# Causal mask and two transposes moved in a fused two-layer attention kernel, with elastic slots and two-head units

## The chip, the cores and the metric

The kernel runs on one core of a Trainium2 chip. The time is device microseconds of that core for one execution; the figure to be predicted is the median of the runs of the changed kernel.

## The reference, cut to what matters

Two transformer layers on 2048 tokens of 128 channels. Layer 0 adds causal attention of 16 heads of 8 channels (rotary, RMS-normed queries and keys) and four passes of a top-1 mixture of 16 experts. Layer 1 adds causal attention with one shared key and value head, and a block with a second causal attention of 16 heads and a mixture of four experts. So softmax attention over 2048 tokens is computed for 3 x 16 heads:

```python
scores = jnp.einsum('bhtd,bhsd->bhts', q, k) / jnp.sqrt(jnp.float32(D))
scores = jnp.where(causal[None, None], -jnp.inf, scores)
att = jax.nn.softmax(scores, axis=-1)
y = jnp.einsum('bhts,bhsd->bhtd', att, v)
```

## The kernel before, in words

Heads go in groups of four (HG), 12 groups in all: groups 0 to 3 for layer 0, 4 to 11 for layer 1. Queries and keys of 8 channels are split into three bf16 parts each and packed to 64 rows a head, so two heads fill the 128 partitions. GpSimd packs them token-major (`qtok`, `ktok`, `pool_qk`), SP turns them by DMA transpose into `qT` and `kT` (`turn`).

Attention has two sides that run at the same time, on different groups.

- The maxima side (the "units"): for each of 16 row tiles t of 128 queries and each chunk kc of up to 512 keys (`COMBOS`, 40 a group), and each of four heads, TensorE computes scores into a PSUM bank (`scores`, L625, tile of 64 rows by 128 columns of the array) and VectorE takes the row maximum into `mpart`: L1077 for blocks below the diagonal, L1073 for those on it, which adds `mask_row` (zeros and a triangle of -1e30) in the same instruction. A diagonal block is 128, 256, 384 or 512 keys wide. `finish_max` reduces `mpart` to the negated maximum and splits it into two bf16 numbers (`mtok`). TensorE transposes them (`turn_max`, L578) into the bank `misc`, ScalarE copies them (L912, `read_max`), and SP writes them with four small DMAs (L378, `max_to`) into two rows of `qT`, so that the next matmul subtracts the maximum by itself.
- The output side (the "steps", 40 a group: chunk c of 512 queries, key tile j up to 4c+3): `scores_t` computes transposed scores into `st` (L599, mask on the diagonal by matmuls L603 and L606 with 64-row operands), ScalarE takes the exponential (L927), `weigh` multiplies by the values (L640, fp32, four heads side by side in column tiles of 32) into `oacc`, with a column of ones for the sum. At a chunk's end ScalarE copies `oacc` (L918), TensorE transposes it (`turn_out`, L586) into `misc`, and VectorE takes the reciprocal of the sums (L1049) and multiplies (L1052) into `y`.

The order is written out by hand as slots. Slot i holds one output step S and one combo M (four units); M leads by 40 slots in layer 0 (the first 40 slots are spread over the waits for scatter and gather DMAs of the expert layers, `WINDOWS`) and by 22 in layer 1, whose first 22 slots run beside the projection of its queries. So layer 0 ends with 40 slots of output steps alone, layer 1 with 22. In a slot TensorE issues: unit 0, `scores_t` of the next step (first half), unit 1, `scores_t` (second half), unit 2, `weigh` of this step, unit 3, then the turns if any. The banks `sq0`, `sq1` and, away from the turns, `misc` hold the units. `take_misc` makes TensorE wait for the last reader of `misc`. GpSimd works through its list in order: `pool_v` (values into `vpad`), `pool_qk` of the next group in one burst, and in layer 1 `heads_norm` for two groups (long instructions over all heads). SP takes its queue in order: maxima, turns, and the loads of other stages. VectorE clears the unused columns of `vpad` just ahead of layer 0's first `weigh` (L1297).

Of the kernel before, what the change touches and what calls it, by code (L numbers as in the profile page):

```python
# [29 lines left out]
P = 128  # L30
# [42 lines left out]
M_AT = {w: i for i, (_, w) in enumerate(SLOTS) if w}  # L73
ENDS = [(g, c) for g in range(3 * GL) for c in range(NCH)]
MAX_AT = {M_AT[g, CHUNK_END[c]] + 1: (g, c) for g, c in ENDS}
OUT_AT = {S_AT[g, CHUNK_END[c]]: (g, c) for g, c in ENDS}
TURN_AT = {S_AT[g - 2, CHUNK_START[-1] + 4 * c + 3]: (g, c) for g, c in ENDS if g in (2, 3) or g >= GL + 2}
# [3 lines left out]
SPARE = 2  # L81
MISC_SLOTS = {*MAX_AT, *(i + 2 for i in OUT_AT)}
UNIT_BANK, UNIT_BEFORE = [], []
_last = {0: -1, 1: -1, SPARE: -1}
for _i, (_, _m) in enumerate(SLOTS):
    for _h in range(HG if _m else 0):
        _clear = (_i not in MISC_SLOTS or _h <= 1) and _i - 1 not in MISC_SLOTS
        _b = min((b for b in _last if _clear or b != SPARE), key=lambda b: _last[b])
        UNIT_BANK.append(_b)
        UNIT_BEFORE.append(_last[_b])  # L90
        _last[_b] = len(UNIT_BANK) - 1
# [10 lines left out]

PROJECT_AT = {**{M_AT[3 * GL - 1, NSTEP - 1] + 2 + n: ("yTa", n) for n in range(4)},
              **{M_AT[3 * GL - 1, NSTEP - 1] + 8 + n: ("proja", n) for n in range(4)}}
NORM_AT = {S_AT[GL + n, 14]: n for n in range(2)}
# [11 lines left out]
def const_at():  # L117
    at, out = 0, {}
    for name, n in CONSTS.items():
        out[name] = (at, at + n)  # L120
        at += n
    return out, at

# [22 lines left out]
def build(nc, a, out):  # L146
    cat, ncon = const_at()
    with ExitStack() as ctx:
# [56 lines left out]
        qtok = part(NT * HG * OPR // 2).bitcast(BF16).rearrange("p (t h r) -> p t h r", h=HG, r=OPR)  # L205
        ktok = part(NT * HG * OPR // 2).bitcast(BF16).rearrange("p (t h r) -> p t h r", h=HG, r=OPR)
# [10 lines left out]
        mT = [part(256).bitcast(BF16) for _ in range(2)]  # L217
# [3 lines left out]
        vpad = [part(NT * HG * 32).rearrange("p (t h d) -> p t h d", h=HG, d=32) for _ in range(2)]  # L221
# [4 lines left out]
        oT = [part(512) for _ in range(2)]  # L226
        assert at[0] <= 25600
        hidden = [big[:, 27 * P + 1024 * i:27 * P + 1024 * i + 1024].rearrange("p (k t) -> p k t", k=2)
                  for i in range(2 * 6)]
        mask_row = sb("mask_row", [P, 512], BF16)  # L230


        masked = [consts[:, 128 + 256 * i:384 + 256 * i].bitcast(BF16) for i in range(2)]
        masked.append(sb("masked", [P, 512], BF16)[:, :])
        mpart = sb("mpart", [P, 2, 4, HG, NCH])
        negm = sb("negm", [P, 2, 4, HG])
        mtok = sb("mtok", [P, 2, 4, HG, 2], BF16)
        rec = sb("rec", [P, 2, 4, HG])
# [26 lines left out]
        sq = [ps("sq0", [P, 512]), ps("sq1", [P, 512])]  # L265
        misc = ps("misc", [P, 512])
        sq_ring = sq + [misc]
# [43 lines left out]
        negm_ready, mT_done, mT_read = sem("negm_ready"), sem("mT_done"), sem("mT_read")  # L311
        st_done, exp_done, pv_done = sem("st_done"), sem("exp_done"), sem("pv_done")
        o_read, oT_done, y_done = sem("o_read"), sem("oT_done"), sem("y_done")
# [35 lines left out]
        def turn(sp, g, c):  # L349

            for dst, src in ((kT, ktok), (qT, qtok)):
# [44 lines left out]
        def _(sp):  # L396
# [42 lines left out]
            for c in range(NCH):  # L439
                sp.wait_ge(turned[c], 32 * 3 * GL)  # L440
# [1067 lines left out]
```

## Time and profile before

| what | us |
|---|---|
| median of three runs | 1979.68 (1976.29 to 1982.07) |
| the profiled execution | 1988.24, span 1986.4 |
| expert layers of layer 0, with the maxima of group 0 in their waits | 0 to 557 |
| attention of layer 0 | 557 to 932 |
| projection, norm, keys and queries of layer 1, its first maxima | 932 to 1040 |
| attention of layer 1, both blocks | 1040 to 1854 |
| end: norm and mixture of four experts | 1854 to 1986 |
| TensorE, VectorE, ScalarE, GpSimd busy | 1664.4, 1382.8, 1082.6, 293.4 |

PE is TensorE's matmuls, PEld its weight loads, DVE VectorE, ACT ScalarE, POOL GpSimd, SPq SP's DMA queue. A TensorE instruction is drawn from its start to a modelled end, with its latency, so neighbours overlap and the distance between starts is the better measure of cost. The same holds for VectorE's instructions, which overlap by some 0.1 us. PEclk is the granted TensorE clock, as a part of 2.4 GHz. A wait is put down to the engine that ended it last.

### The profile page before, as it was taken

The numbers are of one execution on the slowest core, as the hardware profiler recorded it, in microseconds if no ns is written. First come the engines' busy times: TensorE is split into PE (matmuls) and PEld (weight loads), VectorE is DVE, ScalarE is ACT, GpSimd is POOL, SyncE is SP. The second block draws the span as 40 slices with busy tenths as digits, with TensorE's granted clock in tenths as the row PEclk, the third lists the DMA queues.
The fourth block names the chain that finished last, engine by engine and source line by source line (L and its number), as shares of the span: only waits on it lengthen the run. The fifth ranks groups of instructions, "written<-read, shape, count | busy, mean of one in ns | idle before, by whom it ended". The sixth has DMA issues, their size and how long they took to land.

```text
span 1986.4 us, 34821 instructions
## 1 busy us (share of the span) xinstructions
PE 1664.4 (84%) x12756; PEld 773.9 (39%) x12756; DVE 1382.8 (70%) x3656; ACT 1082.6 (54%) x1493; POOL 293.4 (15%) x330
## 2 busy tenths in 40 slices
PE   5762967868789999987488988999999999999798
PEld 3762934837522323222222232323232323233455
DVE  4534446364589898921679897989898989895322
ACT  2321411313257676787326766676767676777552
POOL 2134033043320200000211214202020200000000
PEclk9875966958889999999579998999999999999899
DMA  7221231212401011000220100101010201001000
GB/s 275 58 54 35 64 73 49 61 28 60 97 3 29 17 23 23 1 2 1 43 43 1 34 12 12 33 12 33 12 33 12 34 12 34 2 1 37 1 0 22
DMA packets 144582, 68.29 MB, mean 34 GB/s; under 512 B 107568, under 2 KB 140336, under 8 KB 143008
## 3 DMA queue, kind: packets, MB, share of 16 engines
q1 hardware_dynamic: 139808, 55.64, 12.1%
q0 software_dynamic: 4608, 10.43, 1.8%
q8 instruction: 105, 1.72, 0.4%
q14 instruction: 61, 0.50, 0.1%
HBM read 25.09 MB, written 15.40 MB: 20 GB/s over the span
## 4 chain that ended last, share of the span: by engine, by line
PE 62%; DVE 23%; issue 5%; POOL 4%; ACT 3%; DMA 2%; DVEq 0%; POOLq 0%; ACTq 0%
PE oacc L640 18%; PE sq L625 13%; DVE mpart L1077 12%; PE st L848 6%; PE sq L858 5%; PE st L599 4%; PE misc L625 4%; PE st L754 3%; POOL xs_dram L499 3%; DVE consts L1073 3%; ACT xT L927 2%; DVE masked L1073 2%; PE sq L764 1%; POOL xn L507 1%; PE misc L586 1%
## 5 line engine op out<-in xcount | busy, mean ns | idle before, releaser
L927 ACT ACTIVATE big<-st 128x1024 f32<-128x1024 f32 x480 | 430.7, 897 | 314.9 <-PE st L606 165.1
L625 PE MATMUL sq<-big 64*128 64x512 bf16 (+3 forms) x1422 | 501.5, 379 | 119.4 <-DVE mpart L1077 54.0
L1077 DVE TENSOR_REDUCE mpart<-sq 128x1 f32<-128x512 f32 x870 | 561.5, 684 | 47.0 <-PE sq L625 28.1
L640 PE MATMUL oacc<-big 128*32 128x512 f32 (+3 forms) x1920 | 449.2, 547 | 8.1 <-issue 7.1
L640 PE MATMUL oacc<-xT,big 128*32 128x512 f32 (+3 forms) x1920 | 449.2, 547 | 0.0
L927 ACT ACTIVATE xT<-st 128x1024 f32<-128x1024 f32 x480 | 429.2, 894 | 3.1 <-PE st L606 3.1
L599 PE MATMUL st<-big 64*128 64x512 bf16 (+3 forms) x1920 | 394.7, 355 | 18.3 <-ACT xT L927 11.5
L625 PEld LDWEIGHTS sq<-big 64*128 64x128 bf16 x1422 | 125.1, 94 | 577.6 <-DVE mpart L1077 361.6
L1073 DVE CUSTOM_DVE_ANT_0 consts<-sq,mask_row 128x256 bf16<-128x256 f32 (+3 forms) x552 | 256.0, 492 | 74.8 <-PE sq L625 66.1
L1077 DVE TENSOR_REDUCE mpart<-misc 128x1 f32<-128x512 f32 x282 | 192.8, 684 | 11.4 <-PE sq L625 11.3
L625 PE MATMUL misc<-big 64*128 64x512 bf16 (+3 forms) x498 | 186.2, 374 | 12.4 <-DVE mpart L1073 3.0
L988 ACT ACTIVATE y<-st 128x512 f32<-128x512 f32 x124 | 74.1, 597 | 168.6 <-PE st L848 168.6
L848 PE MATMUL st<-big,y 128*128 128x128 f32 x992 | 139.4, 286 | 1.8 <-DVE big L1277 1.6
L599 PEld LDWEIGHTS st<-big 64*128 64x128 bf16 x1920 | 107.1, 95 | 85.0 <-ACT big L927 40.0
L858 PE MATMUL sq<-big,y 128*128 x992 | 129.7, 275 | 0.0
L848 PEld LDWEIGHTS st<-big,y 128*128 128x128 f32 x992 | 128.3, 202 | 2.6 <-DVE big L1277 2.1
L479 POOL COPY big<-big 128x512 f32<-128x512 f32 x12 | 7.5, 633 | 816.0 <-PE oacc L640 609.2
L858 PEld LDWEIGHTS sq<-big,y 128*128 128x128 f32 x992 | 120.1, 192 | 0.0
L606 PE MATMUL st<-bcon 64*128 64x128 bf16 x768 | 117.4, 220 | 0.0
L1073 DVE CUSTOM_DVE_ANT_0 masked<-misc,mask_row 128x128 bf16<-128x128 f32 (+3 forms) x216 | 102.7, 475 | 17.5 <-PE misc L625 10.8
L640 PEld LDWEIGHTS oacc<-big 128*32 128x32 f32 x1920 | 70.0, 108 | 109.0 <-issue 87.3
L1275 DVE COPY y<-big 128x512 f32 x124 | 54.2, 437 | 81.7 <-PE st L848 76.2
(200 smaller groups left out, 1724.5 us busy)
## 6 DMA issues: line engine op xcount, KB each, us to landing
big<-in_w SPq DMA_DIRECT2D x8, 1024.0 KB, 14.0
y<-xs_dram SPq DMA_DIRECT2D x28, 256.0 KB, 3.1
ys_dram<-big SPq DMA_DIRECT2D x28, 256.0 KB, 2.4
big<-big SPq DMA_DIRECT2D x192, 2.0 KB
xs_dram<-big POOLq DMA_DIRECT2D x1, 1984.0 KB, 13.6
big<-in_moe_w SPq DMA_DIRECT2D x1, 1728.0 KB, 7.0
big<-big SPq DMA_TRANSPOSE x96, 3.2
x<-in_x SPq DMA_DIRECT2D x1, 1024.0 KB, 5.4
```

Source lines behind the costliest of these rows:

```text
L499: pool.indirect_dma_start(xs_dram, bass.IndirectOffsetOnAxis(ap=slot[:, t:t + 1], axis=0), xn[:, t, :], None).then_inc(scattered, 16)
L599: m = pe.matmul(st[a_][:, b, off:512], kT[gpar][rows[b], j, a_, :], qT[gpar][rows[b], 4 * c + off // P:4 * c + 4, a_, :], start=True, stop ...
L606: m = pe.matmul(st[a_][:, b, off:off + 128], eye64[rows[b], 0:128], mask64[rows[b], 0:128], start=False, stop=True)
L625: pe.matmul(o[:, 0:n], qT[gpar][rows, t, h // 2, :], kT[gpar][rows, 4 * kc:4 * kc + n // P, h // 2, :], start=True, stop=True).then_inc(sq ...
L640: m = pe.matmul(oacc[32 * h:32 * h + 32, off:512], vpad[gpar][:, j, h, :], probs[s % 2][h // 2][:, h % 2, off:512], start=(j == 0), stop=( ...
L754: m = pe.matmul(banks[n % 4], block_w(blk), rhs, start=(k == 0), stop=(k == ki - 1))
L848: m = pe.matmul(banks[2 + i % 2][:, tok(k)], w1s[:, i % 2, tok(k)], xsT[:, i % 2, :], start=True, stop=True)
L858: m = pe.matmul(sq[i % 2][:, 0:C], hT[:, i % 3, tok(k)], w2[:, bass.ds(e * FF + k * C, C)], start=(k == 0), stop=(k == KF - 1))
L927: act.activation(probs[s % 2][a_][:, :, off:512], st[a_][:, :, off:512], ACT.Exp)\
L988: act.activation(hT[:, s % 3, :], banks[2 + s % 2], ACT.Silu).then_inc(silu_done, 1)
L1073: dve.tensor_tensor_reduce(masked[UNIT_BANK[u]][:, 0:n], unit[:, 0:n], mask_row[:, 512 - n:512], 1.0, -3.0e38, ALU.add, ALU.max, accum_out ...
L1077: dve.tensor_reduce(m, unit[:, 0:n], AX.X, ALU.max).then_inc(max_done, 1)
```

## The change

- The mask of diagonal units moves to TensorE: `scores` adds, for each head of a diagonal block, a matmul of the 128 x 128 identity (`identb`) with `mask_qk` into the last 128 columns. VectorE takes a plain maximum.
- Row tiles whose diagonal block has 128 or 256 columns take heads (0, 2) and (1, 3) together: two blocks in one bank, one VectorE instruction with two results. A group has 144 units instead of 160.
- The maxima go by DMA: VectorE writes the two bf16 parts into `qtok`, and SP transposes the four row tiles of `qtok` into `qT` again (one DMA transpose a chunk). `turn_max`, `read_max` and the four small DMAs go. `qtok` has two buffers.
- The outputs go by DMA: GpSimd separates the two 16-bit halves of `oT` (`out_split`), SP transposes them (`out_turn`), GpSimd joins them (`out_merge`), VectorE takes the reciprocal, GpSimd multiplies (`out_scale`). These stand 1, 1, 4, 7 and 8 slots after the step. `misc` becomes a third bank of the units, used in turn.
- Slots are elastic: units are spread over the steps by a weight for VectorE's work (`vector_share`) against one for the output side (`tensor_share`), from the lead on up to the last 22 steps of a layer. Nine empty slots close each layer.
- GpSimd's work is cut up: packing in six parts on steps 22, 24, ... 32, `heads_norm` in nine parts. The transposes of `kT` and `qT` stand on the last four steps of a group instead of steps 27, 31, 35, 39.
- `vpad` has 9 columns a head instead of 32, so it isn't cleared; `weigh` loads 9 columns. One matmul writes all of `oacc` ahead of layer 0.

```diff
+def heads_of(t, kc):
+    return [(0, 2), (1, 3)] if kc == t // 4 and t % 4 < 2 else [(h,) for h in range(HG)]
+UNITS = [(t, kc, heads) for t, kc in COMBOS for heads in heads_of(t, kc)]
...
+def vector_share(u):
+    g, i, t, kc, heads = unit(u)
+    return 0.07 + len(heads) * min(512, (t + 1) * P - 512 * kc) / 960 + 0.19 * (i in END_UNIT)
+def tensor_share(s):
+    c, j = STEPS[s]
+    return 0.3 + 1.5 * (1 - max(0, j - 4 * c) / 4)
...
+    rate = sum(map(vector_share, range(at, end))) / sum(tensor_share(s) for _, s in seq[:len(seq) - TAIL])
+    for i, (g, s) in enumerate(seq):
+        owed += rate * tensor_share(s)
+        lo = at
+        while at < end and (owed >= vector_share(at) / 2 or i == len(seq) - TAIL):
+            owed -= vector_share(at)
+            at += 1
+        slots.append(((g, s), range(lo, at)))
...
         def max_to(sp, g, c):
-            sp.wait_ge(mT_read, 4 * g + c + 1)
-            for h in range(HG):
-                row = 64 * (h % 2) + MROW
-                sp.dma_start(qT[g % 2][row:row + 2, 4 * c:4 * c + 4, h // 2, :],
-                             mT[c % 2][2 * h:2 * h + 2, :].rearrange("e (t k) -> e t k", k=P))\
-                  .then_inc(m_loaded[c], 16)
+            sp.wait_ge(negm_ready, 4 * g + c + 1)
+            sp.dma_start_transpose(qT[g % 2][:, 4 * c:4 * c + 4, :, :].rearrange("p t a k -> p (t a) k"),
+                                   qtok[g % 2][:, 4 * c:4 * c + 4, :, :].rearrange("p t h r -> p (t h r)"))\
+              .then_inc(m_loaded[c], 16)
...
+        def out_turn(sp, g, c):
+            sp.wait_ge(split_done, 4 * g + c + 1)
+            need(sp, merge_done, 4 * g + c)
+            sp.dma_start_transpose(turned_o.rearrange("p (n k) -> p n k", k=P), halved).then_inc(o_turned, 16)
...
+        def out_split(pool, g, c):
+            k = 4 * g + c
+            pool.wait_ge(o_read, k + 1)
+            need(pool, o_turned, 16 * k)
+            pool.tensor_copy(halved.rearrange("p (e q) -> p e q", e=2),
+                             oT[c % 2].bitcast(U16).rearrange("p (q e) -> p e q", e=2)).then_inc(split_done, 1)
+        def out_merge(pool, g, c):
+            k = 4 * g + c
+            pool.wait_ge(o_turned, 16 * (k + 1))
+            need(pool, y_done, k - 3)
+            pool.tensor_copy(whole[c].rearrange("p n d -> p (n d)").bitcast(U16).rearrange(
+                                 "p (n d e) -> p n d e", d=D + 1, e=2),
+                             turned_o.rearrange("p (e n d) -> p n d e", e=2, d=32)[:, :, 0:D + 1, :])\
+                .then_inc(merge_done, 1)
+        def out_scale(pool, g, c):
+            k = 4 * g + c
+            pool.wait_ge(recip_done, k + 1)
+            pool.tensor_tensor(y[:, 4 * c:4 * c + 4, kqv_at(g), :].rearrange("p t (h d) -> p t h d", d=D),
+                               whole[c][:, :, 0:D].rearrange("p (t h) d -> p t h d", h=HG),
+                               rec[:, c, :].rearrange("p (t h) -> p t h", h=HG).unsqueeze(3)
+                               .to_broadcast([P, 4, HG, D]), ALU.mult).then_inc(y_done, 1)
...
-            def scores(g, s, h):
+            def scores(u):
-                pe.matmul(o[:, 0:n], qT[gpar][rows, t, h // 2, :], kT[gpar][rows, 4 * kc:4 * kc + n // P, h // 2, :],
-                          start=True, stop=True).then_inc(sq_done, 1)
+                need(pe, max_done, u - 2)
+                nh = len(heads)
+                o = sq[u % 3][:, 0:nh * n].rearrange("p (h k) -> p h k", h=nh)
+                for k, h in enumerate(heads):
+                    rows = slice(64 * (h % 2), 64 * (h % 2) + 64)
+                    m = pe.matmul(o[:, k, :], qT[gpar][rows, t, h // 2, :],
+                                  kT[gpar][rows, 4 * kc:4 * kc + n // P, h // 2, :], start=True, stop=kc < c)
+                    if kc == c:
+                        m = pe.matmul(o[:, k, n - P:n], identb, mask_qk, start=False, stop=True)
+                m.then_inc(sq_done, 1)
...
             for i in range(lo, hi):
-                S, M = SLOTS[i]
+                S, us = SLOTS[i]
+                parts = split_units(us)
+                for u in parts[0]:
+                    scores(u)
                 for a_ in range(2):
                     if ahead:
                         scores_t(*ahead, a_)
+                    for u in parts[1 + a_]:
+                        scores(u)
                 if S:
                     weigh(*S)
+                for u in parts[3]:
+                    scores(u)
-                if i in MAX_AT:
-                    turn_max(*MAX_AT[i])
-                if i - 2 in OUT_AT:
-                    turn_out(*OUT_AT[i - 2])
```

## Rows read from the trace of the kernel before

**Rows 1.** Page, part 1: busy time, share, instructions of each engine.

```profile
PE 1664.4 (84%) x12756; PEld 773.9 (39%) x12756; DVE 1382.8 (70%) x3656; ACT 1082.6 (54%) x1493; POOL 293.4 (15%) x330
```

**Rows 2.** Windows by stage: start:end, us, busy (count) per engine, PEclk, DMA, GB/s.

```profile
557.00:932.00 375.00, 347.12 (x3015) 107.74 (x3016) 279.76 (x741) 279.19 (x347) 17.15 (x23) 0.99 0.07 13
...
1080.00:1854.00 774.00, 711.29 (x6011) 234.90 (x6011) 659.70 (x1739) 544.39 (x670) 98.56 (x114) 0.98 0.11 20
```

**Rows 3.** Timeline, ScalarE, copies of oacc: start, us, engine, line, operation.

```profile
1146.08 0.61 ACT L918 ACTIVATE big<-oacc 128x512 f32<-128x512 f32 x1
...
1259.48 0.61 ACT L918 ACTIVATE big<-oacc 128x512 f32<-128x512 f32 x1
...
1461.89 0.61 ACT L918 ACTIVATE big<-oacc 128x512 f32<-128x512 f32 x1
...
1562.62 0.60 ACT L918 ACTIVATE big<-oacc 128x512 f32<-128x512 f32 x1
```

**Rows 4.** Windows, a steady stretch with maxima and one without.

```profile
1602.00:1703.00 101.00, 94.48 (x808) 30.86 (x800) 91.33 (x249) 71.91 (x90) 0.61 (x1) 1.00 0.12 22
...
847.00:932.00 85.00, 74.07 (x739) 24.35 (x732) 12.10 (x48) 73.73 (x96) 0.00 (x0) 1.00 0.01 1
```

**Rows 5.** Timeline, VectorE, masked reduces of 384 columns, then plain reduces.

```profile
1562.15 0.55 DVE L1073 CUSTOM_DVE_ANT_0 masked<-misc,mask_row 128x384 bf16<-128x384 f32 x1
...
1562.63 0.55 DVE L1073 CUSTOM_DVE_ANT_0 consts<-sq,mask_row 128x384 bf16<-128x384 f32 x1
...
1576.87 1.88 DVE L1077 TENSOR_REDUCE mpart<-sq 128x1 f32<-128x512 f32 x3
```

**Rows 6.** Timeline, TensorE, first matmuls of four weigh steps.

```profile
1504.38 0.62 PE L640 MATMUL oacc<-big 128*32 128x512 f32 x2
...
1506.34 0.62 PE L640 MATMUL oacc<-big 128*32 128x512 f32 x2
...
1508.44 0.62 PE L640 MATMUL oacc<-big 128*32 128x512 f32 x2
...
1511.86 0.62 PE L640 MATMUL oacc<-big 128*32 128x512 f32 x2
```

**Rows 7.** Timeline, TensorE, unit, transposes of the maxima, unit.

```profile
1409.17 0.39 PE L625 MATMUL sq<-big 64*128 64x512 bf16 x1 [0.39 <-DVE mpart L1073]
1409.49 0.39 PE L578 MATMUL misc<-bcon,mtok 128*8 128x128 bf16 x4
1409.81 0.33 PE L625 MATMUL sq<-big 64*128 64x384 bf16 x1
```

**Rows 8.** DMA transposes: issue on SP (ns min/median/max); page: median us to landing.

```profile
L352 SPq DMA_TRANSPOSE big<-big x96: 1232/1339/2382, 256.2 to 1662.2; - x96
...
big<-big SPq DMA_TRANSPOSE x96, 3.2
```

**Rows 9.** Lines by form, GpSimd: out<-in, forms, count, busy us, mean ns, idle before.

```profile
L459 POOL CAST big<-big 128x512 bf16<-128x512 f32 x120 | 70.8, 618 | 25.8 <-DMA big<-big 22.3 <-POOL big L545 0.3
...
L462 POOL TENSOR_TENSOR big<-big 128x512 f32<-128x512 f32 x40 | 48.2, 1206 | 3.2
```

**Rows 10.** The line of VectorE's cast in the maxima: duration ns min/median/max.

```profile
L1040 DVE CAST mtok<-negm x48: 178/179/2793, 271.5 to 1811.3; 128x16 bf16<-128x16 f32 x48
```

**Rows 11.** Chain of work at the start of layer 0: start, us, what.

```profile
550.81 6.71 issue
557.52 1.93 PE oacc L640 x8
```

**Rows 12.** Timeline, VectorE, clearing vpad, first of two.

```profile
551.97 1.28 DVE L1297 MEMSET big<- 128x1472 f32 x1 [0.37 <-DVE xn L1291]
```

**Rows 13.** Windows, inside a gather of the expert layers.

```profile
396.00:406.00 10.00, 5.07 (x12) 1.35 (x12) 5.48 (x12) 0.60 (x1) 7.56 (x8) 0.50 0.21 52
```

**Rows 14.** Chain of work at the end of layer 0.

```profile
928.42 0.60 ACT big L918
...
930.47 0.67 PE st L695 x4
```

More of the change, by code:

```diff
@@ L122, in const_at, with split_units @@
     return out, at
+def split_units(us):
+    n = [(len(us) + 3 - k) // 4 for k in (2, 1, 3, 0)]
+    return [us[sum(n[:k]):sum(n[:k + 1])] for k in range(4)]
 def need(eng, sem, value):
@@ L216, in build @@
         rest = part(NT * HG * D).rearrange("p (t h d) -> p t h d", h=HG, d=D)
-        mT = [part(256).bitcast(BF16) for _ in range(2)]
+        qtok.append(packed())
         assert at[0] <= EXPERTS_AT
@@ L226, in build @@
         oT = [part(512) for _ in range(2)]
+        halved = part(512).bitcast(U16)
+        turned_o = part(512).bitcast(U16)
+        whole = [part(4 * HG * (D + 1)).rearrange("p (n d) -> p n d", d=D + 1) for _ in range(NCH)]
         assert at[0] <= 25600
@@ L444, in _, with pack_part @@
             sp.wait_ge(out_done, 16)
-        def pack(eng, steps, slot_, which):
-            for i in range(3):
-                pack_part(eng, steps, slot_, which, i)
-        def pack_part(eng, steps, slot_, which, i):
-            src = group(1 if which == "Q" else 0, slot_)
-            dst = qtok if which == "Q" else ktok
+        def pack_part(eng, steps, g, which, i):
+            src = group(1 if which == "Q" else 0, kqv_at(g))
+            dst = qtok[g % 2] if which == "Q" else ktok
+            if which == "Q" and i == 0:
+                steps(eng.memset(dst[:, :, :, MROW:MROW + 2], 0.0))
             places = ((0, 1, 3), (2, 4), (5,)) if which == "Q" else ((0, 2, 5), (1, 4), (3,))
@@ L500, in _ @@
                                             xn[:, t, :], None).then_inc(scattered, 16)
-                if l == LAYERS - 1:
-                    pool_qk(pool, steps, 1)
+                for n in range(6 if l == LAYERS - 1 else 0):
+                    pool_qk(pool, steps, 1, n)
                 pool.wait_ge(scattered, 256 * (l + 1))
@@ L871, in _ @@
             pe.wait_ge(w_in, 16 * 12)
+            pe.matmul(oacc[:, :], identb, bcon[:, 0:512], start=True, stop=True)
             attn_pe(pe, LEAD0, L1_AT)
@@ new lines, in recip_out @@
+            def recip_out(g, c):
+                k = 4 * g + c
+                dve.wait_ge(merge_done, k + 1)
+                need(dve, y_done, k - 3)
+                dve.reciprocal(rec[:, c, :], whole[c][:, :, D]).then_inc(recip_done, 1)
+            for i in range(lo, hi):
+                for n, u in enumerate(SLOTS[i][1]):
+                    if n == 2 and i - RECIP_IN in OUT_AT:
+                        recip_out(*OUT_AT[i - RECIP_IN])
+                    maximum(u)
+                if len(SLOTS[i][1]) <= 2 and i - RECIP_IN in OUT_AT:
+                    recip_out(*OUT_AT[i - RECIP_IN])
@@ L1296, in _ @@
             for par in range(2):
-                steps(dve.memset(vpad[par][:, :, :, D + 1:32], 0.0))
                 dve.memset(vpad[par][:, :, :, D:D + 1], 1.0).then_inc(vpad_set, 1)
@@ L1318, in _ @@
             for which in ("K", "Q"):
-                pack(dve, steps, 0, which)
+                for i in range(3):
+                    pack_part(dve, steps, GL, which, i)
                 steps.sync()
```

282 lines of the change are left out of this document (120 added, 162 removed).

## The prediction

> **What bounds the kernel now.** I read the engine shares, then busy time by stage, then single instructions inside the attention stages, then the chain of work at their ends. TensorE is busy 84% of the span, VectorE 70%, ScalarE 54% [rows 1], but a TensorE instruction is drawn with its latency, so 84% isn't its load. The two attention stages, 557 to 932 us and 1080 to 1854 us, are 58% of the span [rows 2]. Both run at the full TensorE clock (0.99 and 0.98). In a steady one, one group of four heads takes 100.7 us: the copy of oacc that closes chunk 3 stands at 1461.89 and at 1562.62 [rows 3]. VectorE is busy 91.3 of 101 us there and ScalarE 71.9; without maxima to take (847 to 932 us) VectorE falls to 12.1 of 85 and ScalarE, with 73.7 of 85, sets the pace [rows 4].
>
> VectorE's price of a unit is the step from one start to the next, since neighbours overlap. The masked reduce of 384 columns starts every 0.48 us (1562.15, 1562.63), a group of three plain reduces of 512 columns takes 1.88 us, so (1.88 - 0.68)/2 = 0.60 each [rows 5]. That is about n/960 + 0.07 plain and n/960 + 0.08 masked. Four plain units are 2.38 us in a slot.
>
> TensorE's price is its streaming: n columns at 2.4 GHz, 0.216 us for 512. A slot in which it alone is late shows the rest: from one weigh to the next 1.96 us (1504.38 to 1506.34, with four units of 256 columns) [rows 6]. A unit of 256 columns streams for 0.109 us, so everything else in a full slot (four score-transpose matmuls, two by two, 0.43, and weigh, 1.09) is 1.96 - 4 x 0.109 = 1.52 us. For 384, 256 and 128 columns I scale that to 1.13, 0.86 and 0.59. A slot with four plain units of 512 needs 1.52 + 0.86 = 2.38 us of TensorE and 2.38 us of VectorE: the engines are level. The 3.42 us from 1508.44 to 1511.86 [rows 6] is such a slot with a turn in it; eight turns a group (four of maxima, four of outputs) cost about 1 us each beyond their work.
>
> The balance of one group before: TensorE needs 28 x 1.52 + 4 x (1.13 + 0.86 + 0.59) = 52.9 for the output side, 96 x 0.216 + 16 x (0.216 + 0.163 + 0.109 + 0.056) = 29.4 for the units and some 4.2 for the turns: 86.5 of 100.7 us. VectorE needs 57.1 for plain units, 26.5 for masked, 4 for finishing: 88. So 12 to 14 us are lost to order, in slots where one engine has little and waits for the other.
>
> **The change part by part, one steady group.**
>
> *Mask to TensorE.* Each of 64 diagonal heads gets one matmul of the full-height identity with 128 columns, between matmuls of half-height (64 row) tiles. Its stream is 0.053 us. What it really costs is two changes of tile shape. The trace has this: a half-height unit of 512 columns starts at 1409.17 and the full-height transposes of the maxima start at 1409.49, 0.32 later instead of 0.216; the four of them (0.056 each) and the way back to the next unit end at 1409.81, 0.32 after their start, 0.10 more than their stream [rows 7]. So a mask is 0.10 + 0.053 + 0.10 = 0.256 us and 64 are 16.4 us; where weigh follows (about one in four) the way back was paid already, which saves 1.6. Net +14.8 us.
> [...]
>
> *VectorE.* The diagonal units lose 0.01 us each, and those of 128 and 256 columns go two to an instruction. Per diagonal row tile of width 512, 384, 256, 128: 2.38, 1.85, 2 x 0.60, 2 x 0.34 = 6.1 us in place of 4 x (0.615 + 0.48 + 0.345 + 0.215) = 6.6. Four of them save 2.1 us, the multiply that moves to GpSimd 0.8. VectorE goes from 88 to 85 us.
>
> *Turns.* TensorE drops 4.2 us of transposes, ScalarE four copies of 0.59. Output and maxima go by DMA: 8 more transposes a group, each 1.3 us of SP's queue and 3.2 us to landing [rows 8], for 16 small DMAs that go. SP's work is 16 x 1.3 = 21 us of 100. The longest backlog is eight transposes of kT and qT bunched on the last four steps of a group (10.7 us), with the output turn of chunk 3 behind them; VectorE's reciprocal for it stands seven slots later, some 14 us, after a landing of 3.2. It fits, barely. The maxima are wanted four or more slots later, and mostly seven or more (16 us). GpSimd gains split, merge and scale. From its 0.62 us for 512 elements and 1.2 with two inputs [rows 9], I take 1.25 + 0.4 + 0.35 = 2 us a chunk; it has room.
>
> *Elastic slots.* Units are spread by VectorE's cost against the output side's, so VectorE gets the same 2.39 us of units in each full slot. In plain stretches nothing changes (2.49 us a slot against 2.38 needed). In short output steps VectorE no longer holds TensorE up. In diagonal stretches TensorE is late: four tiles' units need 4 x (0.216 + 0.163 + 0.109 + 0.056) + 16 x 0.256 = 6.3 us of TensorE for 6.1 of VectorE, so a full slot has 1.52 + 2.4 = 3.9 us.
> The sum: 52.9 + 29.4 + 14.8 = 97.1 of TensorE, plus 24 plain slots x 0.11 = 2.6 and 1.6 at the chunk starts and VectorE's finishing: **101.3 us** against 100.7. The turn stalls that go are paid for the masks. Bounds: 98 (no stall but 1) to 105 (stalls as now, half of 14).
>
> **By stage, against the profiled 1988.2 us (span 1986.4).**
> - Layer 1, 298 slots (7.45 groups): +0.6 x 7.45 = +4. The second group runs 113 us (1146.08 to 1259.48 [rows 3]) and the first about 106, because VectorE's cast in the maxima (0.18 us, but up to 2.79 [rows 10]) waits behind GpSimd's long instructions of the head norm; cut into parts, 7 us of that may go. Net -3 (-25 to +25).
> - Layer 0, units over 138 slots instead of 120, then 22 slots at ScalarE's pace of 1.75 us (38.5). The 22 hold 16 full steps and twice the three short ones, 29.5 us of output side, so the 138 have 4 x 52.9 - 29.5 = 182, and units of 3 x 44.2 = 133 (29.4 + 14.8 each), stalls 12: 366 in all against 371 (557.5 to the last copy at 928.42). Net -5 (-18 to +10).
> - Start of layer 0: in the hole of 6.71 us ahead of the first weigh [rows 11] VectorE clears the padding of vpad twice, 1.28 us each [rows 12]; that goes: -3 (-3 to 0).
> - The 40 slots of lead inside the expert layers and 22 before layer 1. TensorE runs there at 0.50 [rows 13], that is 1.2 GHz. A mask streams 0.107 us, its two changes take 0.10 to 0.20 each: 0.31 to 0.51, I take 0.35, near the full-clock row, since only the stream is sure to double. The three gather windows each hold 16 masks (5.6 us, half hidden) but fewer units: +3 (-3 to +10). The lead of layer 1 holds 43: +4 (-2 to +10).
> - Ends of both layers. Before, from the copy of oacc at 928.42 to the first dense transpose at 930.47 is 2.05 us [rows 14]. After, the copy 0.6, split 1.25, landing 3.2, merge 0.4, reciprocal 0.25, scale 0.35 and the hops are 6.6: +4.6 at each end; with TensorE idle that long, it may start the dense work at 1.2 GHz. Layer 0 +7, layer 1 (chunk 3 only) +5 (together 7 to 16).
>
> Sum: -3 - 5 - 3 + 3 + 4 + 12 = **+8 us**, 1996 profiled. The median of the runs is 1979.7, 8.5 below the profiled one, so **1988 us** as a median.
>
> **Rivals.**
> 1. *Faster: the stalls go, the masks fit.* TensorE's 86.5 of 100.7 has room, and if elastic slots let it run near its floor, with masks partly overlapping units on the other 64 rows, a group is 98 us: 10.45 groups x -3.3 = -34 against my figure, half of it likely: 1958 to 1970, I take 1960. For it: 12 to 14 us of order losses a group now. Against: plain slots stay level between two engines. It decides below 100 us a group.
> 2. *Slower: a turn by DMA arrives late.* Chain: copy, GpSimd, SP behind eight transposes, DMA, GpSimd, VectorE. If VectorE waits 3 us at each of the 12 group ends, +30: 2018. For it: 10.7 us of backlog against 14 of slack. Against: slack is still positive. It shows from one wait over 1 us of the reciprocal.
>    [...]
> 3. *The masks at half clock cost their whole 0.35 us.* 48 masks in gather windows and 43 in the lead are 32 us, of which I counted 16: +11 to 16, 2001.
> 4. *Two heads in one instruction save nothing.* If 2 x 256 columns cost two instructions, VectorE is back at 88 us; TensorE is the later one, so no change. It is inside the forecast.
>
> **How the numbers follow.** About 0.3% (6 us) can be told from no change. Forecast 0.50 (its own range 1975 to 2001), rival 1 0.24, rival 2 0.14, rival 3 0.12. Faster by over 0.3% (below 1973.7): rival 1 and a tenth of the forecast, 0.28. Within: 0.22. Slower (above 1985.6): 0.50. The range 1957 to 2014 leaves out the far halves of rivals 1 and 2, less than 2 in 10.
>
> **What would show it.** The period of a steady group: 101.3 us. TensorE's unit with mask: 0.26 us from the mask's neighbours beyond the stream. Diagonal slots near 3.9 us with VectorE waiting; no 3.4 us turn slots. VectorE down to about 85 us a group. Wrong would be: a mask next to half-height matmuls at 0.06 us (then 1965 or less); the reciprocal waiting (then 2010 or more); ends of layers without a hole of 5 us.

## The result and the profile after

The changed kernel takes **2008.02 us** (median, 2005.22 to 2010.83) beside 1980.5 us for the kernel before in the same comparison: ratio 1.0142, 95% interval 1.0121 to 1.0164, 27.5 us slower. The profiled execution took 2008.31 us (span 2006.5), 20.1 more than that of before; the other 7.4 us come from the medians: the profiled execution of before was 7.7 us above its median, that of after 0.3.

The engine shares of after, against [rows 1]: VectorE, ScalarE lost work, GpSimd gained it, TensorE is drawn 82 us busier.

```profile
PE 1746.6 (87%) x13141; PEld 790.5 (39%) x13141; DVE 1344.9 (67%) x2646; ACT 1060.3 (53%) x1445; POOL 383.9 (19%) x485
```

The copies of oacc in the timeline of ScalarE, of before (first of either layer, last of the second) and then of after; with [rows 3] and [rows 14] they cut the time into stages.

```profile
566.78 0.60 ACT L918 ACTIVATE big<-oacc 128x512 f32<-128x512 f32 x1
...
1047.67 0.60 ACT L918 ACTIVATE big<-oacc 128x512 f32<-128x512 f32 x1
...
1853.84 0.60 ACT L918 ACTIVATE big<-oacc 128x512 f32<-128x512 f32 x1 [0.55 <-PE oacc L640]
```
```profile
574.80 0.59 ACT L983 ACTIVATE big<-oacc 128x512 f32<-128x512 f32 x1
...
932.04 0.60 ACT L983 ACTIVATE big<-oacc 128x512 f32<-128x512 f32 x1 [0.53 <-PE oacc L712]
...
1063.87 0.60 ACT L983 ACTIVATE big<-oacc 128x512 f32<-128x512 f32 x1
...
1472.85 0.60 ACT L983 ACTIVATE big<-oacc 128x512 f32<-128x512 f32 x1
...
1577.12 0.60 ACT L983 ACTIVATE big<-oacc 128x512 f32<-128x512 f32 x1
...
1871.30 0.60 ACT L983 ACTIVATE big<-oacc 128x512 f32<-128x512 f32 x1 [0.53 <-PE oacc L712]
```

| stage (us) | before | after | change | forecast |
|---|---|---|---|---|
| start to first copy | 566.8 | 574.8 | +8.0 | 0 |
| layer 0, first to last copy | 361.6 | 357.2 | -4.4 | -5 |
| to the first copy of layer 1 | 119.2 | 131.8 | +12.6 | +11 |
| layer 1, first to last copy | 806.2 | 807.4 | +1.2 | -3 |
| last copy to the end (profiled times) | 134.4 | 137.0 | +2.6 | +5 |

The forecast counted layer 0 from its first weigh, not from its first copy. By that cut the stretch up to the first weigh grew by 3.4 us (557.52 to 560.89, forecast 0), and layer 0 from there to its last copy by 0.3 (370.9 to 371.2, forecast -5).

A steady group is 104.3 us (1472.85 to 1577.12) against 100.7 [rows 3]. Over the five full groups from the third of layer 1 on, by their last copies, the mean is 104.1 against 101.1. Busy time in it, and VectorE's waits in the same stretch (us in total, times, longest):

```profile
1473.00:1577.00 104.00, 101.24 (x832) 31.77 (x831) 88.39 (x161) 69.57 (x84) 19.84 (x30) 1.00 0.25 41
```
```profile
DVE mpart L1116 <- PE sq L697: 13.6, 27, 1.2
DVE mpart L1116 <- PE sq L694: 2.0, 4, 0.9
```

VectorE has 88.4 us of work and waits 13.6 for units with a mask (L697) and 2.0 for units without one (L694). One diagonal slot, from a weigh (L712) to the next, 4.40 us, in TensorE's timeline:

```profile
1543.86 0.60 PE L712 MATMUL oacc<-big 128*9 128x512 f32 x2
...
1545.69 0.28 PE L694 MATMUL sq<-big 64*128 64x256 bf16 x1
...
1545.90 0.23 PE L697 MATMUL sq<-bcon 128*128 128x128 bf16 x1
...
1546.06 0.28 PE L694 MATMUL sq<-big 64*128 64x256 bf16 x1
...
1546.27 0.23 PE L697 MATMUL sq<-bcon 128*128 128x128 bf16 x1
...
1548.26 0.60 PE L712 MATMUL oacc<-big 128*9 128x512 f32 x2
```

The mask starts 0.21 us after its unit of 256 columns, and the next unit 0.16 after the mask. Between matmuls of one shape the distances are shorter: in e1_half_height a mask of the unit's own shape starts 0.11 to 0.12 after such a unit (1), and in e3_mask_twice the second of two masks 0.06 to 0.07 after the first (2). That is (0.21 - 0.11) + 0.16 = 0.26 us for a mask, 0.10 at either end for the change of tile shape, as [rows 7] had it for the maxima.

The end of layer 0 in the chain of waits, against [rows 14]: the output's own turn stands between the copy at 932.04 and the first dense transpose (L765), a hole of 6.13 us where 2.05 were.

```profile
932.70 1.05 POOL big L544
...
933.76 3.05 DMA big<-big
...
936.87 0.47 POOL big L552
...
937.71 0.41 POOL y L560
...
938.17 2.83 PE st L765 x12
```

### The profile page after: what moved, and what is told of

The parts are those of the page before. It is cut to its first block, busy times and chain, and to the rows that moved or that the text cites. A ratio compares the mean times of both kernels' runs of the same rounds, so it can differ in the third digit from the quotient of the medians.

```text
span 2006.5 us, 34592 instructions
## 1 busy us (share of the span) xinstructions
PE 1746.6 (87%) x13141; PEld 790.5 (39%) x13141; DVE 1344.9 (67%) x2646; ACT 1060.3 (53%) x1445; POOL 383.9 (19%) x485
## 4 chain that ended last, share of the span: by engine, by line
PE 62%; DVE 19%; issue 9%; POOL 5%; DMA 3%; ACT 2%; DVEq 0%; POOLq 0%; ACTq 0%
PE sq L694 14%; PE oacc L712 14%; DVE mpart L1116 13%; PE st L670 6%; PE sq L697 6%; PE st L918 6%; PE sq L928 5%; PE st L824 3%; POOL xs_dram L584 3%; PE sq L834 1%; ACT xT L992 1%; POOL xn L592 1%; PE oacc L867 1%; DMA big<-big 1%; PE st L677 1%
## 5 line engine op out<-in xcount | busy, mean ns | idle before, releaser
L1116 DVE TENSOR_REDUCE mpart<-sq 128x1 f32<-128x512 f32 (+2 forms) x1728 | 1038.6, 654 | 236.7 <-PE sq L697 179.3
L694 PE MATMUL sq<-big 64*128 64x512 bf16 (+3 forms) x1920 | 611.2, 374 | 62.6 <-DVE mpart L1116 33.4
L992 ACT ACTIVATE big<-st 128x1024 f32<-128x1024 f32 x480 | 430.9, 898 | 390.7 <-PE st L677 201.5
L712 PE MATMUL oacc<-big 128*9 128x512 f32 (+3 forms) x1920 | 438.6, 536 | 3.1 <-ACT xT L992 1.6
L712 PE MATMUL oacc<-xT,big 128*9 128x512 f32 (+3 forms) x1920 | 438.5, 536 | 0.0
L992 ACT ACTIVATE xT<-st 128x1024 f32<-128x1024 f32 x480 | 429.1, 894 | 11.6 <-PE st L677 9.9
L694 PEld LDWEIGHTS sq<-big 64*128 64x128 bf16 x1920 | 158.0, 94 | 578.2 <-DVE mpart L1116 486.8
L697 PE MATMUL sq<-bcon 128*128 128x128 bf16 x768 | 183.2, 239 | 0.0
L544 POOL COPY big<-big 128x1024 uint16<-128x1024 uint16 x48 | 49.8, 1038 | 514.1 <-ACT big L983 442.2
L697 PEld LDWEIGHTS sq<-bcon 128*128 128x128 bf16 x768 | 74.4, 97 | 155.8 <-issue 128.1
L592 POOL DMA_INDIRECT xn<-ys_dram,slot x64 | 63.1, 986 | 285.6 <-DMA ys_dram<-big 266.0
L674 PE MATMUL st<-bcon 64*128 64x64 bf16 x768 | 97.1, 192 | 0.0
## 6 DMA issues: line engine op xcount, KB each, us to landing
big<-in_w SPq DMA_DIRECT2D x8, 1024.0 KB, 13.8
```

The lines of the kernel that those rows point to most:

```text
L592: pool.indirect_dma_start(xn[:, t, :], None, ys_dram, bass.IndirectOffsetOnAxis(ap=slot[:, t:t + 1], axis=0))\
L674: m = pe.matmul(st[a_][:, b, off:off + 64], eye64[rows[b], 64:192], mask64[rows[b], 64:128], start=False, stop=False)
L694: m = pe.matmul(o[:, k, :], qT[gpar][rows, t, h // 2, :], kT[gpar][rows, 4 * kc:4 * kc + n // P, h // 2, :], start=True, stop=kc < c)
L697: m = pe.matmul(o[:, k, n - P:n], identb, mask_qk, start=False, stop=True)
L712: m = pe.matmul(oacc[32 * h:32 * h + D + 1, off:512], vpad[gpar][:, j, h, :], probs[s % 2][h // 2][:, h % 2, off:512], start=(j == 0), sto ...
L992: act.activation(probs[s % 2][a_][:, :, off:512], st[a_][:, :, off:512], ACT.Exp)\
```

## The experiments

**1. e1_half_height.** The mask keeps to the head's own 64 rows, in two matmuls, so the tile shape isn't changed between unit and mask. The constant behind it is the same triangle, laid out for 64 rows.

```diff
-m = pe.matmul(o[:, k, n - P:n], identb, mask_qk, start=False, stop=True)
+pe.matmul(o[:, k, n - P:n], eye64[rows, 64:192], mask_qk[rows, :], start=False, stop=False)
+m = pe.matmul(o[:, k, n - 64:n], eye64[rows, 0:128], mask_qk[rows, 0:64], start=False, stop=True)
...
-put("mask_qk", np.where(r[None, :] > r[:, None], MASKED, 0.0))
+put("mask_qk", np.where(r[None, :] > half, MASKED, 0.0))
```

> The changed kernel, but the mask of each diagonal head is added by two matmuls with 64-row operands (128 and 64 columns) on the head's own half of the array, as the output side does it, so that the tile shape never changes between unit and mask. Theory (the change of tile shape is what the mask costs): a mask falls from 0.26 us to about 0.08, TensorE needs 11.5 us less in a group, VectorE becomes the bound again, and a steady group falls from 104.3 to 95 to 98 us; with what the masks cost at 1.2 GHz ahead of the two layers the whole is 1915 to 1940 us, below both kernels. Rival (what the change lost went to the chain of turns by DMA and GpSimd, or to waits that VectorE has there): a group stays within 2 us of 104.3 and the whole within 1990 to 2008.

Measured: **1875.64 us**, ratio to before 0.9467 (0.9434 to 0.95): 132 us less than with full-height masks. The timeline: a unit of 256 columns with its first mask 0.11 us later, then a unit of 128 columns, two masks, next unit, 0.15 us in all. Then the steady group, 92.9 us.

```profile
1156.24 0.27 PE L694 MATMUL sq<-big 64*128 64x256 bf16 x1
...
1156.35 0.22 PE L697 MATMUL sq<-bcon 64*128 64x128 bf16 x1
...
1531.13 0.23 PE L694 MATMUL sq<-big 64*128 64x128 bf16 x1
...
1531.20 0.22 PE L697 MATMUL sq<-bcon 64*128 64x128 bf16 x1
1531.25 0.19 PE L698 MATMUL sq<-bcon 64*128 64x64 bf16 x1
...
1531.28 0.22 PE L694 MATMUL sq<-big 64*128 64x128 bf16 x1
```
```profile
1465.50:1558.40 92.90, 89.98 (x899) 30.85 (x896) 87.22 (x161) 69.26 (x85) 19.84 (x30) 1.00 0.26 45
```

VectorE's 88.4 and ScalarE's 69.6 us hardly moved; the group lost 11.4 us, 64 x (0.256 - 0.083) = 11.1, with 0.083 for the 0.08 us from the first mask to the next unit above. So the time that the changes of shape cost is on the path in full. By stage, against after: 14.6 us less up to the first copy, 34.4 in layer 0, 11.3 to layer 1, 77.7 in layer 1, and 3.4 more at the end. The total is 39 us below my range. Part of that is the group itself, 92.9 us where I expected 95 to 98: at least 2.1 us in each of some ten groups. The stages ahead of the layers also gave more than the masks' own cycles (see 8).

**2. e3_mask_twice.** The full-height mask is issued twice in a row.

> The changed kernel with each full-height mask matmul issued twice in a row (the same -1e30 added twice, same result). Theory (cost is the change of tile shape, paid once for both): the second adds only its stream, 0.056 us at full clock and 0.11 at half, 3.6 us a group and some 5 us ahead of the layers: 2035 to 2055 us. Rival (every full-height matmul between units costs 0.26 us, whatever stands before it): 16.8 us a group, 2160 us or more. Second rival (TensorE is not late in the diagonal stretches): no change, 2005 to 2012.

Measured: 2049.24 us, ratio 1.0336 (1.0295 to 1.0377); four steady groups take 107.5 to 108.2 us, 3.3 to 3.6 more than the same groups of the changed kernel, where 3.6 was expected. Unit, two masks:

```profile
1578.29 0.38 PE L694 MATMUL sq<-big 64*128 64x512 bf16 x1
1578.60 0.23 PE L697 MATMUL sq<-bcon 128*128 128x128 bf16 x1
1578.66 0.22 PE L698 MATMUL sq<-bcon 128*128 128x128 bf16 x1
```

0.31 us from the unit to the mask, where e1_half_height, without a change of shape, has 0.22 to 0.23; 0.06 from mask to mask (0.065 to 0.068 throughout layer 1 from 1200 us on). The second mask has the shape of the first and adds no more than that: what costs is the change of shape, not the mask.

**3. e4_one_head.** One head in every unit.

```diff
-return [(0, 2), (1, 3)] if kc == t // 4 and t % 4 < 2 else [(h,) for h in range(HG)]
+return [(h,) for h in range(HG)]
```

> The changed kernel with every head a unit of its own (160 units a group, none with two heads); all else as changed. Theory: TensorE's work is the same and it is TensorE that is late in diagonal stretches, VectorE pays 16 more fixed parts of 0.07 us a group (1.1 us): 2006 to 2018 us. Rival (two heads in one bank hold TensorE up, since both must be done before VectorE can start, and block three banks): faster than changed, 1995 to 2004 us.

Measured: 2005.63 us, ratio 1.0124 (1.0081 to 1.0167). The interval holds the changed kernel's ratio (1.0142), and the time falls between my two ranges, so neither is confirmed: pairs bring no time here. They do take work off VectorE, which is busy for 1362.7 us without them and 1344.9 with them.

**4. e5_even.** `tensor_share` returns 1.0: every step of the output side gets the same share of the units, counted by VectorE's cost.

> The changed kernel with units spread evenly over the output steps by VectorE's cost (every step has the same weight, where it had 1.8 for a full one down to 0.675). Theory: in the twelve short steps of a group VectorE again holds TensorE up, and full slots have about 10% fewer units, 1 to 3 us a group slower: 2015 to 2040 us. Rival (the diagonal stretches decide, wherever the units stand): within 5 us of the changed kernel.

Measured: 2004.62 us, ratio 1.0118 (1.0078 to 1.0159). The rival held: the weights from 0.675 to 1.8 bring nothing. The mean of the same five steady groups is 103.5 us against 104.1.

**5. e6_half_even.** The same even weights with half-height masks.

> Edit: the kernel with half-height masks (e1_half_height, 1875.6 us, steady group 92.9 us of which VectorE works 87.2), with the weights of the slots made even (every step of ScalarE takes the same share of units) in place of 0.3 to 1.8. The elastic slots brought nothing while TensorE was late behind its full-height masks (e5_even, 2004.6 us). Theory: with TensorE at 90 of 92.9 us the slots of a chunk's end, which hold the narrow steps, now run short of TensorE and those at its start leave VectorE waiting, so that even weights lose 1 to 3 us per group of eleven or so: 1885 to 1905 us. Rival: the elastic weights are worth nothing in any of these kernels, and the gain of e1_half_height over the kernel before comes from elsewhere (masks off VectorE, outputs and maxima off TensorE): 1870 to 1880 us.

Measured: **1858.19 us**, ratio 0.9374 (0.9347 to 0.9401), the fastest kernel of this study and 17 us *faster* than e1_half_height; theory and rival both fell. Mean slots over five steady groups, from weigh to weigh: with the elastic weights the slot that ends a chunk and the one that begins the next take 2.42 to 2.47 us, with even ones 2.06 to 2.38. In the changed kernel such a slot looks like this in ScalarE's timeline (exps L992, copy L983), and the windows of the two slots from 1480.90 show ScalarE busy through both, and VectorE for 1.57 of 2.47 in the second (the columns are those of [rows 2]):

```profile
1480.79 1.02 ACT L992 ACTIVATE big<-st 128x1024 f32<-128x1024 f32 x1 [0.69 <-PE st L670]
1481.71 1.02 ACT L992 ACTIVATE xT<-st 128x1024 f32<-128x1024 f32 x1
1482.61 0.60 ACT L983 ACTIVATE big<-oacc 128x512 f32<-128x512 f32 x1
1483.09 1.04 ACT L992 ACTIVATE big<-st 128x1024 f32<-128x1024 f32 x1
```
```profile
1480.90:1483.36 2.46, 2.00 (x18) 0.62 (x16) 2.46 (x5) 2.46 (x4) 0.09 (x1) 1.00 0.00 0
1483.36:1485.83 2.47, 2.45 (x17) 0.52 (x17) 1.57 (x3) 2.47 (x3) 0.95 (x1) 1.00 0.12 23
```

Elastic slots shrink the narrow steps (1.30 us against 2.1 to 2.2), and in the slots behind them ScalarE, with two exps of 1024 and a copy in a row, is busy throughout. That this is what the weights lose was read from the trace; no run with weights that count ScalarE was made. By stage, 8.7 of the 17 us lie in layer 0 and 7.0 in layer 1.

**6. e7_before_half_mask.** The kernel before with the mask alone moved, half-height, and a plain maximum on VectorE.

```diff
-pe.matmul(o[:, 0:n], qT[gpar][rows, t, h // 2, :], kT[gpar][rows, 4 * kc:4 * kc + n // P, h // 2, :],
-          start=True, stop=True).then_inc(sq_done, 1)
+m = pe.matmul(o[:, 0:n], qT[gpar][rows, t, h // 2, :], kT[gpar][rows, 4 * kc:4 * kc + n // P, h // 2, :],
+              start=True, stop=kc < c)
+if kc == c:
+    pe.matmul(o[:, n - P:n], eye64[rows, 64:192], mask_qk[rows, :], start=False, stop=False)
+    m = pe.matmul(o[:, n - 64:n], eye64[rows, 0:128], mask_qk[rows, 0:64], start=False, stop=True)
+m.then_inc(sq_done, 1)
...
-if kc == t // 4:
-    dve.tensor_tensor_reduce(masked[UNIT_BANK[u]][:, 0:n], unit[:, 0:n],
-                             mask_row[:, 512 - n:512], 1.0, -3.0e38, ALU.add, ALU.max,
-                             accum_out=m).then_inc(max_done, 1)
-else:
-    dve.tensor_reduce(m, unit[:, 0:n], AX.X, ALU.max).then_inc(max_done, 1)
+dve.tensor_reduce(m, unit[:, 0:n], AX.X, ALU.max).then_inc(max_done, 1)
...
-put("mask_qk", np.where(r[None, :] > r[:, None], MASKED, 0.0))
+put("mask_qk", np.where(r[None, :] > half, MASKED, 0.0))
```

> Edit: the kernel before, with only the mask moved: the two half-height matmuls of e1_half_height after the scores of a diagonal unit, and a plain maximum on VectorE; slots, the turn of outputs and maxima on TensorE, and one head per unit are those of the kernel before. Theory A (the gain of 8 us per group in e1_half_height is the sum of the turns taken off TensorE and of the slots, and the mask alone is worth little, as the masked reduce cost VectorE only a little more than the plain one): TensorE gets 64 x 0.083 = 5.3 us per group more, VectorE 1 us less, and the time is 1975 to 1995 us. Rival B (the mask alone carries it, as the masked reduce is the reason that VectorE falls behind): 1900 to 1950 us.

Measured: 1998.82 us, ratio 1.0085 (1.0058 to 1.0113), just beyond A's range and slower than before. VectorE's work went from 1382.8 to 1380.1 us, TensorE's from 1664.4 to 1686.4:

```profile
PE 1686.4 (84%) x14292; PEld 834.4 (42%) x14292; DVE 1380.1 (69%) x2888; ACT 1082.2 (54%) x1493; POOL 293.4 (15%) x330
```

So even the cheap mask is no gain by itself: a masked reduce costs VectorE hardly more than a plain one, 554 against 552 ns in the mean at 384 columns and 421 against 417 at 256 (1270 to 1570 us, before and e7).

**7. e8_half_one_head and e10_half_fixed.** e1_half_height with one head in every unit (as in 3), and that again with the slots of the second layer as the kernel before has them.

```diff
+    if first:
+        n = len(seq)
+        slots = [(seq[i - lead] if i >= lead else None, range(u0 + HG * i, u0 + HG * i + HG) if i < n else range(0))
+                 for i in range(n + lead)]
```

> Edit: e1_half_height with one head in every unit (16 units more per group, no pairs). With full-height masks pairs brought nothing (e4_one_head, 2005.6 us), TensorE being the late one. Theory: with VectorE working 87.2 of 92.9 us per group, 16 instructions more at the fixed cost of some 0.07 us put 1.1 us per group on the path: 1882 to 1892 us. Rival: the time in which VectorE waits for a group (5.7 us) takes it in, or shorter units come free sooner: 1870 to 1879 us.

> Edit: e8_half_one_head (half-height masks, one head per unit, both turns by DMA, 1903.2 us), with the slots of the second layer as the kernel before has them: exactly four units in each, whatever their width; the first layer keeps its elastic slots. In the second layer it differs from e7_before_half_mask (1998.8 us; first to last copy of an output there 818.2 us) by the turns alone, and from e8_half_one_head (749.8 us there) by the slots alone. Theory A (turns taken off TensorE carry the gain; slots, as even weights in place of elastic ones won 17 us, carry little or nothing of it): 740 to 765 us from first to last copy of the second layer, 1893 to 1920 us in all. Rival B (with four units in each slot the diagonal ones pile up in a few slots, so that the slots carry about half): 775 to 800 us there, 1928 to 1955 us in all.

Measured: 1903.23 us (ratio 0.9593, 0.956 to 0.9625) and 1920.32 us (0.9716, 0.97 to 0.9733). Both theories fell short in e8: pairs are worth 2.4 us per group (95.5 to 93.1, means over five), twice my price. e10 is at the upper edge of A's ranges, with 765.0 us in the layer. It keeps more of the change than the turns that its expectation names: the packing and the head norm in parts, the narrower `vpad`, the transposes at the end of a group. With the others this takes the second layer apart, from first to last copy:

| kernel | layer 1 | step |
|---|---|---|
| before | 806.2 | |
| + half-height mask (e7) | 818.2 | +12.0 |
| + outputs and maxima turned by DMA, with all else of the change (e10) | 765.0 | -53.2 |
| + elastic slots (e8) | 749.8 | -15.2 |
| + pairs (e1) | 729.7 | -20.1 |
| even weights (e6) | 722.7 | -7.0 |
| after = e1 with full-height masks | 807.4 | +77.7 on e1 |

**8. e9_lead_half.** The changed kernel with half-height masks in the two leads only.

```diff
+lead = U_AT[u] < LEAD0 or L1_AT <= U_AT[u] < L1_AT + LEAD1
+if lead:
+    pe.matmul(o[:, k, n - P:n], eye64[rows, 64:192], mask_hf[rows, :], start=False, stop=False)
+    m = pe.matmul(o[:, k, n - 64:n], eye64[rows, 0:128], mask_hf[rows, 0:64], start=False, stop=True)
+else:
+    m = pe.matmul(o[:, k, n - P:n], identb, mask_qk, start=False, stop=True)
...
+put("mask_hf", np.where(r[None, :] > half, MASKED, 0.0))
```

> Edit: the changed kernel, with half-height masks only in the units ahead of the first weighing of a layer (the slots of the two leads); all other masks stay full-height. It tells the part of the loss that lies ahead of the layers, where TensorE's granted clock stayed at 0.50 (1.2 GHz) although it was drawn busy, from that of the steady groups. Theory A (full-height masks and the low clock they run at make the lead long, and nothing of it is won back later): the first copy of an output comes 12 to 15 us sooner (574.80 to 560 to 563) and the first of the second layer another 9 to 12 us, the steady group stays 104.3 us, and the time is 1980 to 1990 us. Rival B (the clock stays low ahead of the layers for another reason, so that only the masks' own cycles are won): 4 to 6 us at either place, 1996 to 2002 us.

Measured: 1996.05 us, ratio 1.007 (1.0044 to 1.0096): B's total. The places tell more than the total. The first copy stands at 567.9 (6.9 us sooner than in after), and the stage from the last copy of layer 0 to the first of layer 1 is 9.6 us shorter, the one near B and the other inside A. The steady groups are unchanged (104.2 to 104.9 us against 103.1 to 104.9), and some 3 us each were lost again in layer 1 and at the end. Windows of after, of e1 and of e9 (TensorE busy first, granted clock the third figure from the end):

```profile
565.00:570.00 5.00, 5.00 (x38) 1.64 (x41) 2.27 (x5) 1.66 (x4) 0.00 (x0) 0.50 0.01 2
570.00:575.00 5.00, 5.00 (x32) 1.44 (x24) 1.39 (x2) 2.29 (x4) 0.00 (x0) 0.50 0.00 0
575.00:580.00 5.00, 5.00 (x26) 1.19 (x25) 2.37 (x7) 2.42 (x4) 1.04 (x1) 0.58 0.63 81
1040.00:1050.00 10.00, 10.00 (x33) 2.52 (x32) 8.65 (x15) 2.05 (x2) 0.00 (x0) 0.50 0.00 0
```
```profile
555.00:560.00 5.00, 5.00 (x78) 2.58 (x74) 3.99 (x9) 2.93 (x5) 0.00 (x0) 0.94 0.02 5
560.00:565.00 5.00, 4.48 (x33) 0.99 (x33) 4.09 (x10) 4.47 (x6) 1.04 (x1) 1.00 0.40 76
```
```profile
550.00:555.00 5.00, 2.82 (x24) 0.86 (x24) 4.59 (x12) 1.54 (x3) 0.00 (x0) 0.84 0.28 52
555.00:560.00 5.00, 5.00 (x34) 1.42 (x28) 2.87 (x5) 1.19 (x2) 0.00 (x0) 0.50 0.00 0
...
565.00:570.00 5.00, 5.00 (x29) 1.65 (x26) 2.38 (x6) 2.74 (x4) 1.04 (x1) 0.50 0.00 0
570.00:575.00 5.00, 5.00 (x27) 0.79 (x24) 2.94 (x7) 3.29 (x4) 0.47 (x1) 0.53 0.75 107
...
1040.00:1050.00 10.00, 9.72 (x96) 3.71 (x96) 8.17 (x17) 6.33 (x10) 1.46 (x2) 1.00 0.15 28
```

With full-height masks after the first weigh, after stays at 0.50 until 579 us and e9 until 574, TensorE drawn busy without a gap from 565 and from 555 on; e1, which from the first weigh on differs from e9 by the shape of the masks alone, is at full clock by 560. Both had the high clock for a moment (0.84 in the mean of 550 to 555 in e9) and lost it after TensorE had stood idle ahead of the first weigh, for 2.2 us in e9 and 2.5 in e1; e1 alone soon had it back. Ahead of layer 1 the kernels reach the same place at different times, so the distance to the first copy there is what compares: the clock rises some 9 us ahead of it in e9 and in before, 8 in e1, 3.5 in after. From the first weigh to the first copy of layer 0 e9 takes 13.8 us, after 13.9, and e1 8.4.

## Why the prediction came out as it did

The forecast (slower by 8 us, 1988 us; range to 2014) had the sign and the mechanism: the mask goes from an engine for which it is nearly free to one for which it costs two changes of shape (0.10 us each), and that eats what turns and slots give. Its size was off, by 20 us.

- *The price of a mask*, "0.10 + 0.053 + 0.10 = 0.256 us", was right to the hundredth, and it is on the path in full (1, 2). That the change of shape is what costs was my reading of [rows 7]; the runs show it: 0.08 us a mask in the shape of its unit, 1875.6 us in all (1), and 0.06 to 0.07 for the second of two masks (2). The terms by columns hold as well. In after, the stretches from the start of a unit of 128, 256, 384 or 512 columns to that of its mask take 0.16, 0.21, 0.27 and 0.32 us at a granted clock of 1.00 (layer 1), and 0.22, 0.32, 0.43 to 0.45 and 0.54 at 0.50 (565 to 576 and 1043 to 1058 us): 384 columns more are 0.16 us or 0.32, so 2.4 or 1.2 columns a ns, which is what the 2.4 and 1.2 GHz of the prediction stand for.
- *The steady group*, "101.3 us", was 104.3, and 104.1 in the mean of five. The step on VectorE held: its drawn work fell from 91.3 [rows 4] to 88.4 us, by the 3 that it took off. The waits were mis-sized: they grew from 8.8 to 15.6 us, 13.6 of them for units with a mask. One cause is a row that I misread. I took everything but the units in a full slot as 1.52 us, from the slot at 1504.38, "with four units of 256 columns". VectorE's timeline of before shows the units of that slot:

```profile
1505.69 0.42 DVE L1073 CUSTOM_DVE_ANT_0 consts<-sq,mask_row 128x256 bf16<-128x256 f32 x1 [0.55 <-PE sq L625]
...
1506.05 0.28 DVE L1073 CUSTOM_DVE_ANT_0 consts<-sq,mask_row 128x128 bf16<-128x128 f32 x1
...
1506.26 0.28 DVE L1073 CUSTOM_DVE_ANT_0 masked<-misc,mask_row 128x128 bf16<-128x128 f32 x1
...
1506.47 0.29 DVE L1073 CUSTOM_DVE_ANT_0 consts<-sq,mask_row 128x128 bf16<-128x128 f32 x1
```

  One unit has 256 columns and three have 128, so the rest of the slot is 1.96 - 0.109 - 3 x 0.056 = 1.68 us. In slots without masks this did little harm, since they take 2.46 us where I had 2.49. In some twelve slots with masks, where TensorE is late, 0.16 us each make about 1.9 of the missing 3 us; this is an estimate. It also left less room on TensorE than the 12 to 14 us that rival 1 builds on. The term "24 plain slots x 0.11 = 2.6 and 1.6 at the chunk starts" left ScalarE out as well, which is busy through the two slots around the end of a chunk (5), but this holds the smaller part: VectorE waits only 2.0 us of the group for units without a mask, and even weights brought 0.6 us a group (4). How the slots with masks share the rest is open; they vary from 3.3 to 4.5 us where I took 3.9 for all.
- *Layer 1*, forecast -3, was +1.2. From the third group on, five full groups took 2.2 to 4.2 us more each (3.0 in the mean, where I had 0.6) and the last one 2.0 less, and the first two gave back 11.6 us where I had 7. So the small net is two errors that nearly cancel. VectorE's cast of 2.79 us in before, at 1086.57, ends 0.04 us after an instruction of 3.75 us on GpSimd (L543, from 1085.58); the longest in layer 1 of after takes 0.38 (L1103).
- *Up to the first copy*, forecast 0 from -3 at the start of layer 0 and +3 in the gather windows, is the largest miss: 8 us. The hole of 6.71 us [rows 11] did go, but the first weigh came at 560.89, 3.4 us later than before, and the first copy 13.9 us after it (9.3 before). The +3 for masks "half hidden" in the gather windows was mis-sized: their shape alone costs 6.9 us there (8). For first steps with masks at a granted clock of 0.50 the forecast had no term. Of the 14.6 us that half-height masks win there, 6.9 belong to the masks of the lead and 5.4 to the first steps (8); 2.3, between e1 and e9 ahead of the first weigh, stay open. Rival 3 (masks at half clock cost their whole price) comes near for the leads: half-height masks win 6.9 and 9.6 us there, where I had counted +3 and +4.
- *Lead of layer 1 and end of layer 0*, +11, was +12.6: 4.1 of it the longer hole at the end (6.13 us; I had 6.6 for it), the rest the lead. My 0.35 us a mask was about right, the trace of after has 0.33 at a granted clock of 0.50 (0.44 from a unit of 128 columns to the next, less the 0.11 that 128 columns take at that clock in before, L578 from 1091.42), but the clock stayed low for longer. The dense work after the hole did start at 0.50, granted from 934.2 to 941.0 us. *Layer 0* itself, -5 from its first weigh, was +0.3; the slow first steps account for 4.6 us of that.
- *Offset.* I carried the 8.5 us between the profiled execution of before and its median over to the change. After's profiled execution stands at its median, so this alone is some 8 us of the 20; by profiled times the forecast was +8 and the change +20.1, 12 us off.
- *Rival 1* (stalls go, faster) needed a group below 100 us; it comes about only where masks have the shape of their units, 92.9 us. *Rival 2* (a turn by DMA late): 3 of VectorE's 48 reciprocals wait for GpSimd, all three in the last slots of a layer, where VectorE has no units left, and none among the steady groups. The price of the turns is the hole at the ends. I had put the relief at 4.2 us of transposes and some order; with what came with them it is about 6 us a group (103.1 to 97.0). *Rival 4* (pairs save nothing on VectorE) is false, pairs take 17.8 us of work off it (3); only its outcome, no change in time, held for the changed kernel, and that ended as soon as VectorE set the pace (20 us in layer 1).

Of the 53 us that e10 gains on e7, 19 lie in the first two groups, in which GpSimd has the head norm, and about 6 in each of the next five. What of it is the turns and what the other edits that e10 has with them (packing and head norm in parts, nine columns of vpad, transposes at the end of a group) wasn't taken apart.

## What to carry to other kernels

Price a small matmul between others by its tile shape first: here 64 masks a group with the shape of their neighbours cost 0.083 us each, with another shape 0.256 (0.33 at a granted clock of 0.50), and that decided between 5% faster and 1.4% slower. Moving work to a busy engine paid here only together with what takes work off it: the mask alone lost 12 us in a layer in which the whole change, with the cheap mask, won 77. Compare weights for slots with even ones: the weights here, which looked only at TensorE and VectorE and left out ScalarE's fixed load, lost 17 us to them. Before a price is taken from one slot, count what the slot holds in the timeline of every engine.

## What the runs showed that I had not expected

TensorE's granted clock can stay at its lower level (0.50) while the engine is drawn busy for 100% of the time: from 565 to 575 us and from 1040 to 1060 us in the changed kernel [the windows of 8]. In the first stretch every diagonal unit has a full-height mask; in the second plain units of 512 columns run until 1044.4 us and units with masks from there. The drawn busy share alone thus doesn't tell the clock. From the first weigh of layer 0 it takes less than 9 us to full clock with half-height masks (e1, by 560), 18 with full-height ones in after and 20 in e9. The masks don't bring a high clock down: in the steady groups, with the same full-height masks, the granted clock is 1.00 throughout (the 104 us window above). Why it stays low in the one place, and whether the changes of shape are what holds it there, no run here shows.
